# Attention, experts and combination in one program block, with more of the softmax sums added on GpSimd

### What does this kernel compute?

```python
xn = layernorm(x)
Q, K, V = xn @ Wq + bq, xn @ Wk + bk, xn @ Wv + bv
attn = softmax(where(causal, -inf, Q @ K.T / sqrt(32)))
a = (attn @ V) @ Wo + bo
comb = top-2 of softmax(xn @ gate_w)
routed = sum_e comb[e] * (silu(xn @ w_gate[e]) * (xn @ w_up[e])) @ w_down[e]
shared = silu(xn @ sw_gate) * (xn @ sw_up) @ sw_down
out = x + a + routed + shared
```

### Which lines change?

The three blocks after the first become one, in which each engine runs its part of attention, experts and combination in turn. Loads and gathers of a later part are issued in the earlier one; buffers are laid out anew so that these fall on what is free by then. The fills of ones in the key rows go to GpSimd. GpSimd now adds 1, 5, 7 and 10 steps in the blocks qb 0 to 3 (before 0, 2, 6 and 10), of a step on the diagonal only the columns that count; TensorE sums the others. Eight more pieces run before the first step. The combination has six banks (two before).

```diff
+                    if i == 2:
+                        pool.wait_ge(xr_ready, TB * i)
+                        pool.memset(k_early[KROWS:QROWS].bitcast(F32), 1.0).then_inc(k_early_ones, 1)
...
-                if full(g) and head_of_block(g):
+                if head_of_block(g):
                     continue
...
+            ADDED_UP_TO = (1, 5, 7, 10)
+            def by_gpsimd(g):
+                _, qb, kt = place(g)
+                return 0 < kt <= ADDED_UP_TO[qb]
-                if full(g) and full(g + 1) and not head_of_block(g):
+                if by_gpsimd(g):
...
+            def summed_apart(b):
+                return [g for g in range(block_start(b) + 1, block_start(b + 1)) if g not in ADDED_BY]
...
-                return t + (3.5 if end_of_block(g) else 0.0)
+                return t + (summed_columns(block_of(g)) * 4 / 2400 if end_of_block(g) else 0.0)
...
-            FIRST = len(pieces_of(0))
+            FIRST = len(pieces_of(0)) + 8
...
+                        if b == LAST_UNIT:
+                            sp.wait_ge(sc_done, HG * block_start(b))
+                            load_expert(sp, 0)
+                sp.wait_ge(x_made, TURN[("sums", len(BLOCKS) - 1)] + 1)
+                load_expert(sp, 1)
...
-                    pool.tensor_tensor(prob_sum[:, b % 2], prob_sum[:, b % 2], probs_of(g), ALU.add
+                    total, q0 = prob_sum[:, b % 2], q_first(g)
+                    pool.tensor_tensor(total[:, :, q0:QB], total[:, :, q0:QB], probs_of(g)[:, :, q0:QB], ALU.add
...
+                    if g == block_start(LAST_UNIT) + 2:
+                        pool.wait_ge(scattered, 16 * len(scatters))
+                        pool.dma_start(slot[:].rearrange("p t o -> p (t o)"), ...
+                    if g == block_start(LAST_UNIT) + 6:
+                        pool.wait_ge(slots_loaded, 16)
+                        gather(pool, 0)
+                        gather(pool, 1)
...
-                dve.memset(k_early[KROWS:QROWS].bitcast(F32), 1.0).then_inc(ones_set, 1)
-                dve.memset(k_other[KROWS:QROWS].bitcast(F32), 1.0).then_inc(ones_set, 1)
...
+                    apart = summed_apart(b)
+                    total_first = q_first(apart[0]) > 0
+                    def total():
+                        pe.wait_ge(added, adds_of(b))
...
+                            if a == len(BLOCKS) - 1:
+                                transpose_x(pe, 0, 0)
                             sums(a)
...
+                    if here and not after:
+                        wo_upper(act, 0)
+                        wo_upper(act, 1)
...
+            IN_RING, BANKS = 4, 6
...
+                sp.wait_ge(gu_used, DK * SLOT_TILES)
+                for t in range(IN_RING):
+                    load_at(sp, t)
+                sp.wait_ge(dn_lo, HC * SLOT_TILES)
+                sp.wait_ge(y_stored, 16 * SLOT_TILES)
...
-                    wait(pe, out_done, t - 1)
+                    wait(pe, out_done, t - BANKS + 1)
...
+            @block.tensor
+            def _(pe):
+                attention_tensor(pe)
+                experts_tensor(pe)
+                combine_tensor(pe)
```

More of the change, by code:

```diff
@@ L815, in layer_kernel, with sb, pb @@
         with ExitStack() as ctx:
-            def sb(name, shape, dt=F32):
-                return ctx.enter_context(nc.sbuf_tensor(name, shape, dt))
             def sem(name):
                 return ctx.enter_context(nc.semaphore(name))
+            layer = ExitStack()
+            def sb(name, shape, dt=F32):
+                return layer.enter_context(nc.sbuf_tensor(name, shape, dt))
+            def pb(name, shape):
+                return layer.enter_context(nc.psum_tensor(name, shape, F32))
             UNITS = B * GROUPS
             RING = 8
+            q_rest = sb("q_rest", [QROWS, 2 * NQB - 1, HG, QB], F32R)
             k_other = sb("k_other", [QROWS, T], F32R)
-            ones = sb("ones_v", [P, DH])
-            q_rest = sb("q_rest", [QROWS, 2 * NQB - 1, HG, QB], F32R)
+            probs = sb("probs", [P, RING, HG, QB])
+            prob_sum = sb("prob_sum", [P, 2, HG, QB])
+            o_raw = sb("o_raw", [P, 2, QB])
+            o_sb = sb("o_sb", [P, 2, QB])
+            inv_sum = sb("inv_sum", [P, 2, QB])
+            sum_T = sb("sum_T", [P, QB])
+            inv_T = sb("inv_T", [P, QB // DH])
             mask = sb("masked_tail", [P, 2 * QB])
             masked_scores = sb("masked_scores", [P, 2, 2 * QB])
+            ones = sb("ones_v", [P, DH])
             chunk_max = sb("chunk_max", [P, 2, 4 * HG * 2])
@@ L849, in queries @@
                 return q_rest[:, n - 1] if n else q_early
[L851 to L855, removed]
+            p_sc = pb("p_sc", [P, SC_BANKS, QB])
+            p_o = pb("p_o", [P, QB])
+            p_prep = pb("p_prep", [P, 2, 2 * QB])
+            layer.close()
+            passing.close()
+            mask_set, ones_set, k_ones_set = sem("mask_set"), sem("ones_set"), sem("k_ones_set")
             k_loaded = [k_early_loaded, sem("k_loaded1")]
@@ L957, in vector_time, with summed_columns @@
                 return (P * (2 * qt + 3) + 2 * 230) / 960
+            def summed_apart(b):
+                return [g for g in range(block_start(b) + 1, block_start(b + 1)) if g not in ADDED_BY]
+            def summed_columns(b):
+                return QB + sum(QB - q_first(g) for g in summed_apart(b))
             def main_time(g):
@@ L982, in spread_over_steps @@
                 lead = 6.0
-                points = [(0.0, ends[0])]
+                points = [(0.0, sum(vector_time(a) for a in ATOMS[:FIRST]))]
                 for b in range(1, len(BLOCKS)):
@@ L992, in spread_over_steps @@
                     hull.append(pt)
-                beside, n, given = [], FIRST, ends[0]
+                beside, n, given = [], FIRST, sum(vector_time(a) for a in ATOMS[:FIRST])
                 for g in range(NG):
@@ L1053, in layer_kernel, with attention_sync @@
             assert all(done_at[b] < block_start(b) - 1 for b in range(1, len(BLOCKS)))
-            block = ctx.enter_context(nc.Block())
-            @block.sync
-            def _(sp):
+            LAST_UNIT = len(BLOCKS) - NQB
+            def attention_sync(sp):
                 def load_q(b):
@@ L1112, in _, with attention_gpsimd @@
                             store_o(b - 2)
+                        if b == LAST_UNIT:
[3 more added lines that the diff above has]
+                load_expert(sp, 1)
                 store_o(len(BLOCKS) - 2)
                 store_o(len(BLOCKS) - 1)
[L1115 to L1119, removed]
+            def attention_gpsimd(pool):
                 pool.memset(mask[:], 0.0).then_inc(mask_set, 1)
@@ L1193, in _, with attention_vector @@
                 take_out(len(BLOCKS) - 1)
-            @block.vector
-            def _(dve):
+            def attention_vector(dve):
                 def piece(a):
@@ L1277, in _, with attention_tensor @@
                         elif what == "sums":
+                            if a == len(BLOCKS) - 1:
+                                xT_lo(dve, 0)
                             invert(a)
-            @block.tensor
-            def _(pe):
+            def attention_tensor(pe):
                 def piece(a):
@@ L1342, in sums @@
                     n = TURN[("sums", b)]
+                    if b == 0:
+                        pe.wait_ge(ones_set, 1)
                     wait(pe, x_read, n - 1)
                     bank = p_prep[:, n % 2]
-                    last = block_start(b + 1)
-                    more = full(block_start(b))
-                    for g in range(last - 5 if more else last - 4, last):
+                    apart = summed_apart(b)
+                    total_first = q_first(apart[0]) > 0
+                    def total():
+                        pe.wait_ge(added, adds_of(b))
+                        for h_ in range(HG):
+                            ins = pe.matmul(bank[h_ * DH:(h_ + 1) * DH, 0:QB], ones[:], prob_sum[:, b % 2, h_, :],
+                                            start=total_first, stop=not total_first)
+                        return ins
+                    if total_first:
+                        total()
+                    for g in apart:
                         q0 = q_first(g)
@@ L1350, in sums @@
                             ins = pe.matmul(bank[h_ * DH:(h_ + 1) * DH, q0:QB], ones[:],
[L1351 to L1357, removed]
+                                            probs_of(g)[:, h_, q0:QB], start=(g == apart[0] and not total_first),
+                                            stop=(g == apart[-1] and total_first))
+                    if not total_first:
+                        ins = total()
                     ins.then_inc(x_made, 1)
-                pe.wait_ge(ones_set, 3)
+                pe.wait_ge(k_early_ones, 1)
                 for a in ATOMS[:FIRST]:
@@ L1374, in _ @@
                         else:
+                            if a == len(BLOCKS) - 1:
```

(174 more changed lines are left out.)

65 lines of the change are left out of this document (22 added, 43 removed).

### What did one profiled run look like?

One profiled execution on the slowest core, in us unless ns is written; L12 is line 12 of the kernel. 1 busy time (PEld: TensorE's weight loads), 2 busy tenths in 40 slices (PEclk: granted clock), 3 DMA queues, 4 the chain that ended last, 5 costly groups with the idle time before them and its releaser, 6 DMA issues. The chain is left out here.

```text
span 2323.0 us, 37451 instructions
## 1 busy us (share of the span) xinstructions
PE 2180.0 (94%) x12572; PEld 1538.1 (66%) x12572; DVE 1474.7 (63%) x2790; ACT 1244.0 (54%) x2341; POOL 1106.5 (48%) x489
## 2 busy tenths in 40 slices
PE   5999999996999999999999999999968999999969
PEld 4787777775555555555555545555447999999857
DVE  4333333335777666676666666765348999999934
ACT  3222221221256565555656556566648999999812
POOL 2211111111157586686848758589714445445400
PEclk9999999997699999999999999999989999999979
DMA  7322333232401102101120110000066444444478
GB/s 217 105 95 92 104 105 105 84 116 65 86 20 38 38 20 55 34 19 38 29 60 20 38 36 22 11 8 9 11 226 176 79 79 76 80 79 74 72 204 258
DMA packets 117630, 178.91 MB, mean 77 GB/s; under 512 B 22880, under 2 KB 47456, under 8 KB 117120
## 3 DMA queue, kind: packets, MB, share of 16 engines
q1 hardware_dynamic: 94448, 130.61, 19.7%
q0 software_dynamic: 18448, 38.24, 9.3%
q10 hardware_dynamic: 4608, 8.39, 0.9%
HBM read 104.95 MB, written 71.70 MB: 76 GB/s over the span
## 5 line engine op out<-in xcount | busy, mean ns | idle before, releaser
L1134 POOL TENSOR_TENSOR prob_sum<-prob_sum,probs 128x2048 f32<-128x2048 f32 x144 | 660.9, 4590 | 338.3 <-ACT probs L1179 326.7
L1179 ACT ACTIVATE probs<-p_sc 128x512 f32<-128x512 f32 (+3 forms) x1184 | 565.9, 531 | 462.1 <-PE p_sc L1321 246.9
L1213 DVE TENSOR_REDUCE chunk_max<-p_prep 128x1 f32<-128x1024 f32 x256 | 304.7, 1216 | 86.0 <-PE p_prep L1298 85.6
L1216 DVE CUSTOM_DVE_ANT_0 masked_scores<-p_prep,masked_tail 128x640 f32<-128x640 f32 (+3 forms) x256 | 253.3, 1019 | 103.8 <-PE p_prep L1298 103.5
L1336 PE MATMUL p_o<-probs,v_all 128*32 128x512 f32 (+3 forms) x2368 | 278.4, 542 | 0.4 <-ACT probs L1179 0.4
L1469 POOL DMA_INDIRECT y_scratch<-ye,slot_token_and_weight x71 | 138.2, 1946 | 239.5 <-ACT ye L1537 239.5
L1554 DVE TENSOR_TENSOR gu_lr<-w_gu,gu_hr 128x704 fp32r<-128x704 f32 x284 | 239.7, 885 | 12.2 <-ACT gu_hr L1502 7.2
L1321 PE MATMUL p_sc<-q_rest,k_early 98*128 98x512 f32 (+3 forms) x608 | 224.8, 403 | 0.0
L1321 PE MATMUL p_sc<-q_rest,k_other 98*128 98x512 f32 (+3 forms) x608 | 220.8, 404 | 1.6 <-ACT probs L1179 0.9
L1298 PE MATMUL p_prep<-k_early,q_rest 96*128 96x512 f32 (+2 forms) x608 | 195.2, 406 | 20.7 <-DVE chunk_max L1213 11.1
L1502 ACT ACTIVATE gu_hr<-w_gu 128x704 fp32r x284 | 208.2, 784 | 7.7 <-issue 3.4
(11 more groups left out here) (214 smaller groups left out, 4322.4 us busy)
## 6 DMA issues: line engine op xcount, KB each, us to landing
q_rest<-q_columns_scratch SPq DMA_DIRECT2D x84, 256.0 KB, 4.6
xs<-in_L_attn_x SPq DMA_DIRECT2D x8, 1024.0 KB, 7.9
xn_scratch<-xn SPq DMA_DIRECT2D x8, 1024.0 KB, 5.5
q_columns_scratch<-qT_h SPq DMA_DIRECT2D x32, 256.0 KB, 2.0
q_columns_scratch<-qT_l SPq DMA_DIRECT2D x32, 256.0 KB, 2.0
xr<-in_L_attn_x SPq DMA_DIRECT2D x32, 256.0 KB, 2.9
y_scratch<-y_sb SPq DMA_DIRECT2D x32, 256.0 KB, 2.0
attention_scratch<-o_sb SPq DMA_DIRECT2D x32, 256.0 KB, 4.9
```

The lines of the kernel that those rows point to most:

```text
L1134: pool.tensor_tensor(prob_sum[:, b % 2], prob_sum[:, b % 2], probs_of(g), ALU.add).then_inc(added, 1)
L1179: act.activation(probs_of(g)[:, h_, q0:QB], p_sc[:, n % SC_BANKS, q0:QB], ACT.Exp, scale=SCALE).then_inc(exp_done, 1)
L1213: dve.tensor_reduce(chunk_max[:, b % 2, at:at + 1], bank, AX.X, ALU.max).then_inc(x_read, 1)
L1216: dve.tensor_tensor_reduce(out=masked_scores[:, n % 2, 0:cols], in0=bank[:, 0:cols], in1=mask[:, 2 * QB - cols:2 * QB], scale=1.0, scalar= ...
```

### How long did it take before?

| what | value |
|---|---|
| median of three runs | 2323.5 us (2323.24 to 2328.13) |
| profiled execution | 2324.7 us, span 2323.0 us, mean granted clock 0.972 |
| TensorE busy over the span | 2180.0 us (94%) |
| VectorE, ScalarE, GpSimd busy | 1474.7, 1244.0, 1106.5 us |
| GpSimd adds into prob_sum (L1134) | 144, 660.9 us in all, 4590 ns each |
| TensorE granted clock, 560 to 620 us | 0.50 (1.2 GHz of 2.4) |
| TensorE granted clock, 1700 to 1720 us and 2210 to 2235 us | 0.50 to 0.51 |

### What happened to the run time?

The edit saved 1.4% of the run time.

The changed kernel takes 2292.7 us (median of four runs, 2287.1 to 2294.7) against 2323.4 us on the same chip: a ratio of 0.9859, 95% interval 0.9838 to 0.9881. It is 31 us faster, where 77 us were forecast. The profiled execution has a span of 2290.2 us (2323.0 before).

The account below looks back on a forecast made before the run. The prediction took TensorE to bound the attention between the seams. Its terms, -26 for the sums and -11, -20 and -20 for the seams, gave -77: 2246 us, range 2226 to 2268, faster 0.96.

Parts of the forecast that it names:

- That TensorE bounds the attention and is freed of 31 us: Attention between the seams: TensorE bounds it, and 2,304 fewer summed columns a unit save 31 us over 8 units.
- That GpSimd keeps up, with 5 us off for waits: Attention: GpSimd's added sums fit on average, about 101 of 110 us; 5 us off for waits leaves -26.
- the seams: TensorE's waits into attention, experts and combination: forecast -11, -20 and -20 us.
- The prediction's strongest way to a slower kernel: Attention: late GpSimd adds cost 5 us at each of 24 sums, 120 against 82 gained, about 2361 us; slower 0.03.
- Eight pieces into the wait for the block maxima, -7 us: Into attention: eight pieces move into TensorE's 8.51 us wait for the block maxima, saving 7 us.
- The fills of ones, -4 us: Into attention: three fills of ones, 8.27 us of TensorE's wait, leave VectorE's path, saving about 4 us.
- Into the experts, -20 us: Into the experts: early gather and weights leave only a split of some 2 us: -18, and -2 for the clock.
- Into the combination, -20 us: Into the combination: the 19.50 us wait becomes a short wait for the first split tile: -19, and -1 for clock.
- the 16 us of the forecast: Combination: y tiles still wait for the last scatter, but six banks let TensorE run about 16 us ahead.

### Why was the prediction wrong?

The main cause: in the blocks of 512 queries with 8 steps (qb 1), GpSimd's fifth add ends 3.2 us after TensorE has come to the sums. TensorE waits there in unit after unit (3.2 us in six of the eight, 4.7 us in the last), and its clock stands at half behind each wait. With that one add given back to TensorE the kernel took 2250.7 us in place of 2292.7; with every add kept and TensorE's sums of those blocks one step later it took 2256.7 us.

- **That TensorE bounds the attention and is freed of 31 us: right, as near as the runs can tell.** With adds of one head in four, so short that TensorE never waited for one, the attention from its first to its last sums took 1024.5 us, against 1057.4 us with the old division of the sums: 32.9 us less, of which 5.4 us are a wait in the last unit that went with the long adds.
- **That GpSimd keeps up, with 5 us off for waits: wrong, and this step missed the time.** The prediction put GpSimd's busy time of 85 in 110 us up to about 101 and read that it fits on average. In the changed kernel it was 92.1 in those 110 us, and GpSimd was late all the same. A block's sums need the block's last add, and a block's adds can begin only when its exponentials exist. In one such block, GpSimd idled 6.70 us ahead of the adds, then worked 24.5 us almost without a pause and came 3.22 us late; spare time elsewhere in the unit was of no use. The waits for adds rose from 3.2 to 29.4 us.
- **The clock was left out of this step.** The prediction had the half clock only at the seams. Behind each 3.22 us wait eight products with the added sums took 1.94 us, where such eight took 1.04 us in the kernel before, and the mean clock from 640 to 1640 us was 0.96, against 1.00 before and 0.99 with one add less. From 0.99 to 0.96 is some 60 us more at half clock, worth about 30 us as an estimate. Windows of the changed kernel put 41 of its 79 us at half clock there directly behind the six waits, worth about 20 us by the same estimate, as much as the waits themselves (19.3 us). Of the rest, 10 us lie behind a wait of 5.4 us in the last unit and 27 us at the ends of four long blocks, where no long wait stood; why the clock fell there is not shown. The Trainium skill tells of the clock in "TensorE: Matmul & The Clock Gate", section "HAM oscillation — how this bites in real kernels": a kernel whose products come in short groups with DMA waits between them loses the full clock at each wait and pays for its return every time. The trace agrees at the six waits of 3.22 us, with 1.94 against 1.04 us, and not at one of 3.67 us in the combination, behind which the clock stayed at 1.00.
- **The prediction's strongest way to a slower kernel named the right mechanism** (late adds on GpSimd) **and the wrong size**: 5 us at each of 24 sums was the price put on it, and eight sums waited, 29.4 us in all. What the waits did to the clock was no part of it.
- **Eight pieces into the wait for the block maxima, -7 us: that came, but the plan of the pieces gave more, by a way that was not forecast.** The wait of 8.5 us went (a new one of 4.04 us came at the next block), and with the old adds the new plan brought the first sums 8.5 us forward (616.7 against 625.2 us). With the old plan of the pieces put back, on top of the old adds, the kernel took 2296.7 us in place of 2274.0: the plan gave 22.7 us, the eight pieces and the new time for the sums together. Through the whole attention TensorE waited less for VectorE to read its banks, 25.1 in place of 38.9 us; the forecast had looked only at the seam.
- **The fills of ones, -4 us: right for the wait.** TensorE's wait there fell from 8.27 to 3.87 us. But with the old adds and the old plan of the pieces, the first sums began only 1.8 us earlier than before (625.2 against 627.0 us).
- **Into the experts, -20 us: nearly.** From the last sums to the first expert product it took 4.0 us in place of 21.3, so 17.2 were won. The gathers that GpSimd now issues in the last unit have a price: they stand between its adds. At the sums of that unit's longest block TensorE waits 5.4 us, in the changed kernel and in every run with whole adds, where it waited 2.96 us before.
- **Into the combination, -20 us: overrated by 5.** The wait of 19.50 us went, but the stretch from the first expert product to the end fell by only 15.0 us. The last tile of the experts waits 4.00 us for VectorE (3.06 before) and then runs at half clock, and TensorE waits 3.67 us more after two tiles of the combination: VectorE works in the order of its program, and its first sum with y stood 6.46 us for the y tile, as its timeline shows:

```profile
2203.68 0.69 DVE L1762 TENSOR_TENSOR acc<-p_a,y_in 128x512 f32<-128x512 f32 x1 [6.46 <-DMA y_in<-y_scratch]
2204.28 0.68 DVE L1749 TENSOR_TENSOR at_l<-at,at_h 128x512 fp32r<-128x512 f32 x1
```

  The split of the third tile (at_l) stands behind that sum in VectorE's program, so that six banks let TensorE run two tiles ahead, and not the 16 us of the forecast.

With the old adds and the old plan of the pieces, what is left of the change (the one block with its early loads, fills and six banks) gave 29.4 us (2296.7 against 2326.1), where the forecast had 44 for the fills, the experts and the combination.

With one add less the kernel came to 2250.7 us, close to the 2246 us forecast, but by luck and not by the forecast's terms: the plan of the pieces gave more than was put down for it and the seams less.

### What carries over to other kernels?

Whether a helper engine keeps up is not read from its busy share over a unit. Follow the chain inside one block instead: when its first input exists, how long its work takes in a row, what else stands in its queue, and when the bounding engine comes to the result. A wait of TensorE costs more than its length when the clock falls behind it, as at the six waits here, so a late result is better taken up one step later in TensorE's program, or a little of the work kept on TensorE. A plan that places work beside other work, such as the pieces here, is worth its own run.

### What did the runs show of the hardware?

The half clock lasted unequally long behind equal waits. Windows of the changed kernel at two of the 3.22 us waits, ending at 783.77 and 1193.85 us:

```profile
782.00:784.00 2.00, 0.23 (x4) 0.23 (x8) 0.00 (x0) 0.00 (x0) 1.85 (x2) 0.83 0.00 0
784.00:786.00 2.00, 2.00 (x16) 0.59 (x12) 0.00 (x0) 0.00 (x0) 0.75 (x1) 0.50 0.04 9
786.00:788.00 2.00, 2.00 (x21) 1.30 (x14) 0.97 (x2) 0.60 (x2) 0.00 (x0) 0.81 0.00 0
...
1194.00:1196.00 2.00, 2.00 (x15) 0.55 (x14) 0.00 (x0) 0.00 (x0) 0.83 (x1) 0.50 0.04 9
1196.00:1198.00 2.00, 2.00 (x18) 1.25 (x11) 0.84 (x2) 0.17 (x1) 0.00 (x0) 0.50 0.00 0
...
1200.00:1202.00 2.00, 2.00 (x10) 0.26 (x9) 1.56 (x2) 0.73 (x2) 2.00 (x1) 0.50 0.00 0
1202.00:1204.00 2.00, 2.00 (x9) 1.20 (x6) 0.32 (x1) 0.62 (x2) 1.04 (x1) 0.71 0.00 0
```

At the first the full 2.4 GHz was back before 787 us, at the second only after 1203, with TensorE busy all the time between. Nor did every wait end in half clock: a wait of 3.67 us at 2205.02 us left the clock at 1.00 (the product behind it took 0.50 us, the next 0.40), and behind one of 2.96 us in the kernel before the eight products with prob_sum took 1.07 us, which is full clock.

The clock also fell where no long wait stood, at the ends of four long blocks of the changed kernel. Just ahead of these windows lie only waits of about 0.5 and 0.3 us:

```profile
872.00:879.00 7.00, 7.00 (x34) 4.30 (x37) 3.48 (x6) 3.20 (x6) 6.71 (x3) 0.51 0.74 177
1145.00:1152.00 7.00, 7.00 (x33) 3.79 (x35) 3.15 (x6) 3.20 (x6) 6.61 (x3) 0.51 0.69 170
1285.00:1292.00 7.00, 7.00 (x34) 3.99 (x36) 3.25 (x6) 3.20 (x6) 6.70 (x3) 0.51 0.24 65
1425.00:1432.00 7.00, 7.00 (x34) 3.98 (x36) 3.25 (x6) 3.20 (x6) 6.70 (x3) 0.51 0.22 59
```

With one add less the clock ran at 1.00 from 655 to 1392 us and then fell as well (0.57 from 1392 to 1400 us). With adds of one head in four, for which TensorE never waited, it still fell to 0.52 from 1257 to 1264 us. So not every fall comes from a late add; what makes the difference was not found.

A whole add of 2,048 columns took 4,588 ns on GpSimd in the changed kernel, as before (4,590), though VectorE was busy for 67% of the attention: single adds took 4,492 to 4,632 ns. The Trainium skill has 4,497 ns for such an add of 2,048 f32 elements in "GPSIMD Engine Reference", section "3.1 Elementwise — side-by-side cycle accounting", and the trace agrees to about 2%.
